# Sampling stage: products over whole row and column groups, and the group mean subtracted after PSUM

**Profile.** One profiled execution on the slowest core, in us unless ns is written; L12 is line 12 of the kernel. 1 busy time (PEld: TensorE's weight loads), 2 busy tenths in 40 slices (PEclk: granted clock), 3 DMA queues, 4 the chain that ended last, 5 costly groups with the idle time before them and its releaser, 6 DMA issues. The chain is left out here.

```text
span 1440.9 us, 27748 instructions; the slowest of 8 cores (1435.1 to 1440.9 us)
## 1 busy us (share of the span) xinstructions
PE 1316.7 (91%) x10686; PEld 738.2 (51%) x10686; DVE 996.1 (69%) x1930; ACT 813.4 (56%) x1409; POOL 237.7 (16%) x268
## 2 busy tenths in 40 slices
PE   3499955999999999999988889999999999989999
PEld 2377743777777777777755123333333333323444
DVE  5544435777777777777745789889898798823663
ACT  2333323766666666666645126666666666676552
POOL 4701113232323232222212400000000000000000
PEclk9655557999999999999988659999999999999999
DMA  9222459767676767676504500000000000001000
GB/s 304 115 102 101 192 163 223 188 147 183 152 185 150 187 148 178 156 176 159 128 7 113 155 0 1 6 1 6 7 1 7 1 18 18 1 6 28 6 6 12
DMA packets 114317, 134.74 MB, mean 94 GB/s; under 512 B 24243, under 2 KB 111711, under 8 KB 112775
## 3 DMA queue, kind: packets, MB, share of 16 engines
q1 hardware_dynamic: 113322, 132.21, 34.5%
q10 hardware_dynamic: 864, 0.77, 0.2%
HBM read 42.22 MB, written 24.49 MB: 46 GB/s over the span
## 5 line engine op out<-in xcount | busy, mean ns | idle before, releaser
L1622 DVE TENSOR_REDUCE maxima_of_parts<-max_ps 128x1 f32<-128x448 f32 x686 | 383.8, 617 | 51.7 <-PE max_ps L1480 44.7
L1678 ACT ACTIVATE weights<-s_ps 128x768 f32<-128x768 f32 (+1 forms) x400 | 308.7, 823 | 147.4 <-PE s_ps L1495 146.9
L958 DVE CUSTOM_DVE_ANT_1 minus_logits<-logits_ps,bias_table 128x784 f32<-128x784 f32 x196 | 189.9, 970 | 78.6 <-PE logits_ps L836 78.6
L1480 PE MATMUL max_ps<-k_stack,q_stack 96*128 96x448 bf16 (+1 forms) x728 | 237.0, 378 | 3.1 <-DVE maxima_of_parts L1622 2.9
L1067 ACT ACTIVATE probs<-minus_logits,minus_max 128x784 f32<-128x784 f32 x196 | 185.6, 947 | 88.2 <-DVE minus_max L958 88.2
L1495 PE MATMUL s_ps<-q_stack,k_stack 99*128 99x384 bf16 (+1 forms) x800 | 197.7, 334 | 6.7 <-ACT weights L1678 5.9
L1508 PE MATMUL sums_ps<-weights,values 128*32 128x384 f32 (+1 forms) x1600 | 175.8, 511 | 0.7 <-ACT weights L1678 0.3
L716 DVE COPY probs_turned<-turned_ps 128x512 f32<-128x512 f32 x196 | 135.3, 690 | 49.1 <-PE turned_ps L860 49.1
L860 PE MATMUL turned_ps<-identity_w,probs 128*128 128x128 f32 x1176 | 163.6, 275 | 1.3 <-ACT probs L1067 0.9
L1480 PEld LDWEIGHTS max_ps<-k_stack,q_stack 96*128 96x128 bf16 (+1 forms) x728 | 66.6, 97 | 170.2 <-DVE maxima_of_parts L1622 133.2
L860 PEld LDWEIGHTS turned_ps<-identity_w,probs 128*128 128x128 f32 x1176 | 133.6, 141 | 32.3 <-issue 23.7
(11 more groups left out here) (220 smaller groups left out, 1523.3 us busy)
## 6 DMA issues: line engine op xcount, KB each, us to landing
k_window_stack<-k_window_parts SPq DMA_DIRECT2D x294, 196.0 KB, 4.1
scratch_samples<-samples_sb SPq DMA_DIRECT2D x5, 3528.0 KB, 11.6
samp<-scratch_samples SPq DMA_DIRECT2D x49, 360.0 KB, 3.1
bias_table<-in_bias_table SPq DMA_DIRECT2D x1, 5408.0 KB, 34.5
q_window_stack<-scratch_qw_parts SPq DMA_DIRECT2D x42, 112.0 KB, 3.9
k_stack<-w SPq DMA_DIRECT2D x42, 112.0 KB, 2.3
patch<-in_patches SPq DMA_DIRECT2D x3, 1152.0 KB, 17.4
scratch_qw_parts<-q_window_parts SPq DMA_DIRECT2D x1, 2352.0 KB, 7.2
```

The source lines that it names most:

```text
L958: dve.tensor_tensor_reduce(out=logit[:, g].rearrange("p (h r c) -> p h r c", h=2, c=RS), in0=wide_bank("logits", n, g)[:, :, 0:HS].rearran ...
L1480: last = pe.matmul(bank[size * place_of:size * place_of + size, 0:ROWT], qs[u][0:KD, j, first:first + size], ks[u][0:KD, j, keys], start=T ...
L1622: dve.tensor_reduce(most[:, half, i, kc:kc + 1], bank[:, 0:ROWT], AX.X, ALU.max).then_inc(max_out, 1)
L1678: act.activation(prob[:, k % RING, :, 0:width], sps[s % 2][:, :, 0:width], ACT.Exp, scale=float(HC ** -0.5)).then_inc(weights_ok, 1)
```

**Starting point.**

- time, median of 3: 1442.37 us (1442.11 to 1443.36)
- the profiled execution: 1442.65 us, span 1440.9 us
- spans of the 8 cores: 1435.1 to 1440.9 us
- mean granted TensorE clock of the cores: 0.904 to 0.906
- busy PE / DVE / ACT / POOL: 91% / 69% / 56% / 16%
- PE sums (`samples_ps`), first and last start: 69.0 and 200.2 us
- loading of `bias_table`, 5408 KB: 34.5 us to landing

**Computes.**

```python
x = x + conv_ref(_gn(x), ...)           # _gn: (v - mean) / sqrt(var + 1e-5), 32 groups
o = gelu(bn(dw3(dw2(dw1(conv1x1(x, Wq, bq))))))
o = conv1x1(o, off_w)                   # 49 windows x 784 places x 2
off = tanh(o) * ranges * 2.0
gy, gx = places(off + grid)
samp = gather(y0, x0, (1-wy)*(1-wx)) + gather(y0, x0+1, (1-wy)*wx) \
     + gather(y0+1, x0, wy*(1-wx)) + gather(y0+1, x0+1, wy*wx)    # zero outside the image
k, v = conv1x1(samp, Wk, bk), conv1x1(samp, Wv, bv)
# attention of each window over its 784 samples, projection, then
# a transformer block (attention over 3136 tokens, 8 experts)
```

**Modification.** The mean is put into the patches where they lie beyond the image (in the rows of taps outside the image, by 32 small transfers from `mean_rows`) and is subtracted from the samples as they leave PSUM, on ScalarE and DVE, together with the scaling. GpSimd's subtraction is gone, and GpSimd spreads the third shot of every set, from the first on. `mean_rows` is made earlier in `prepare`. The mask no longer differs between sets, `select` has 128 rows in place of 36, the offsets' product has 128 columns of weights in place of 36 (the ones behind the 36 belong to later places), and the sums take 32 rows in place of 27. `bias_table` is loaded through ScalarE's queue in place of SyncE's.

```diff
--- before.py
+++ after.py
@@ -44,6 +44,7 @@
 STORE = PER * SET
 FULL = NS // STORE
 LEFT_OVER = NS - FULL * STORE
+OFFSETS = (SETS - 1) * SET + C
 STORES = FULL + 1
 
 TERMS = ((0, 0), (0, 1), (0, 2), (1, 0), (1, 1), (2, 0))
@@ -150,7 +151,7 @@
         bias_scaled = sems("bias_scaled")
         diag_ok, conv_mm, conv_out = sems("diag_ok"), sems("conv_mm"), sems("conv_out")
         features_zeroed = sems("features_zeroed")
-        rows_mm, rows_out, feat_ready = sems("rows_mm"), sems("rows_out"), sems("feat_ready")
+        rows_mm, feat_ready = sems("rows_mm"), sems("feat_ready")
         FIRST = 4
         PARAMS = 5
 
@@ -177,7 +178,7 @@
                 for dst, src in ((gmat, d["group_mean"]), (ident, d["identity"])):
                     sp.dma_start(dst[:], src).then_inc(consts_in, DMA)
                 front.load(sp, d)
-                sp.dma_start(kept.bias[:], d["bias_table"]).then_inc(kept.bias_in, DMA)
+                front.load_means(sp)
                 sp.wait_ge(third_part, BY_DVE)
                 sp.wait_ge(third_by_dve, WH - BY_DVE)
                 sp.dma_start(d["qw_parts"].rearrange("p c t -> c p t"), parts[:]).then_inc(front.q_stored, DMA)
@@ -249,7 +250,10 @@
                 dve.wait_ge(consts_in, 2 * DMA)
                 step(dve.tensor_scalar(diag[:], ident[:], group[:, 0:1], None, ALU.mult))
                 assert count[0] == TO_DIAG
-
+                dve.tensor_copy(front.mean[:], group[:, 0:1])
+                dve.tensor_scalar(front.minus[:], group[:, 0:1], front.rstd[:, 0:1], -1.0, ALU.mult, ALU.mult)
+                dve.wait_ge(rows_mm, 1)
+                dve.tensor_copy(front.mean_rows[:], gps[:, 512 - C:]).then_inc(front.mean_ok, 1)
 
                 dve.wait_ge(zeroed, 3)
 
@@ -273,8 +277,6 @@
                 dve.tensor_copy(c2[:, 1:, 1:], conv_ps(RS // 2, RS // 2)).then_inc(conv_out, 1)
                 for i in range(BY_DVE, WH):
                     third(dve, i, third_by_dve)
-                dve.wait_ge(rows_mm, 1)
-                dve.tensor_copy(front.mean_rows[:], qps[:, 0, 0:C]).then_inc(rows_out, 1)
 
             @block.scalar
             def _(act):
@@ -282,6 +284,7 @@
                 for dst, src in ((wq[:], d["wq_t"]), (small[:, 0:1], d["bq"]), (small[:, 1:2], d["gamma"]),
                                  (small[:, 2:3], d["beta"]), (taps[:], d["conv_taps"])):
                     act.dma_start(dst, src).then_inc(params_in, DMA)
+                act.dma_start(kept.bias[:], d["bias_table"]).then_inc(kept.bias_in, DMA)
                 act.wait_ge(dve_done, TO_VAR)
                 act.activation(std[:], var[:], ACT.Sqrt).then_inc(gn_sqrt, 1)
                 act.wait_ge(zeroed, 3)
@@ -333,12 +336,11 @@
                     last.then_inc(conv_mm, 1)
 
                 pe.wait_ge(dve_done, TO_DIAG)
+                pe.wait_ge(ones_set, 1)
+                pe.matmul(gps[:, 512 - C:], ones[:], diag[:], start=True, stop=True).then_inc(rows_mm, 1)
                 pe.wait_ge(q_padded, WH)
+                pe.wait_ge(front.mean_ok, 1)
                 convolve(0, qpad, PE_ROWS, RS - PE_ROWS, RS)
-                pe.wait_ge(ones_set, 1)
-
-                pe.wait_ge(q_kept, 1)
-                pe.matmul(qps[:, 0, 0:C], ones[:], diag[:], start=True, stop=True).then_inc(rows_mm, 1)
                 pe.wait_ge(conv_out, 1)
                 convolve(1, c1, 0, RS // 2, RS // 2)
                 pe.wait_ge(conv_out, 2)
@@ -355,12 +357,15 @@
         m = Memory(nc, stack)
         self.by_group = m.sb("features_by_group", [C, GROUPS, NW])
         self.mean_rows = m.sb("mean_rows", [C, C])
+        self.mean_ok = sems("mean_rows_ok")
+        self.mean = m.sb("gn_mean", [C, 1])
         self.rstd = m.sb("gn_rstd", [C, 1])
-        self.mask = m.sb("own_sample", [C, SETS, SHOTS, SC])
+        self.minus = m.sb("gn_minus_mean_by_std", [C, 1])
+        self.mask = m.sb("own_sample", [C, SC])
         self.tap_offsets = m.sb("tap_offsets", [C, 2])
         self.patch = m.sb("patch", [C, SETS, SHOTS, C])
-        self.offw = m.sb("off_w_t", [C, 2, SETS * SET])
-        self.select = m.sb("select_sample", [SET, SHOTS, C])
+        self.offw = m.sb("off_w_t", [C, 2, OFFSETS])
+        self.select = m.sb("select_sample", [C, SHOTS, C])
 
         self.q_parts = m.sb("q_window_parts", [C, 3, PIX], BF16)
         self.q_stored = sems("qw_stored")
@@ -380,6 +385,32 @@
         for i in range(self.PIECES):
             sp.dma_start(self.patch[:, self.piece(i)], d["patches"][:, self.piece(i)]).then_inc(self.patch_in[i], DMA)
 
+    def beyond(self):
+
+        yield from ((0, slice(32 * r, 32 * r + 3 * SC), slice(0, SHOTS)) for r in range(RS // (SHOTS * SC)))
+        for s in [RS - 1, *range(0, NS, RS)]:
+            q, i = divmod(s, SET)
+            r, k, j = i // (SHOTS * SC), i // SC % SHOTS, i % SC
+            step = SC if s == RS - 1 else 3 * SC
+            first = 32 * r + j + (step if s == 0 else 0)
+            yield q, slice(first, 32 * r + j + 2 * step + 1, step), slice(k, k + 1)
+
+    def patch_count(self, i):
+
+        return DMA * (1 + sum(self.piece_of(q) == i for q, _, _ in self.beyond()))
+
+    def load_means(self, sp):
+
+        sp.wait_ge(self.mean_ok, 1)
+        waited = set()
+        for q, rows, shots in self.beyond():
+            i = self.piece_of(q)
+            if i not in waited:
+                sp.wait_ge(self.patch_in[i], DMA)
+                waited.add(i)
+            n, count = len(range(*rows.indices(C))), shots.stop - shots.start
+            sp.dma_start(self.patch[rows, q, shots], self.mean_rows[0:n].unsqueeze(1).to_broadcast([n, count, C])).then_inc(self.patch_in[i], DMA)
+
 
 def sample(nc, d, kept, front, sems):
 
@@ -392,20 +423,19 @@
         m = Memory(nc, stack)
         QW = GROUPS * NW
         RING, CONSTS = 3, 4
-        POOL_FROM = 4
+        POOL_FROM = 0
         HALVES = 2
         coef = m.sb("coef", [C, RING, SHOTS, GROUPS, NW])
         shift = m.sb("shift", [C, 2, 2, SHOTS * QW])
         spread = m.sb("spread", [C, RING, SHOTS, GROUPS, NW, SC])
         out_sb = m.sb("samples_sb", [C, 2, NW, STORE])
-        tanhs = m.sb("offset_tanh", [SET, 2, 2 * QW])
-        ops = [m.ps(f"off_ps{u}", [SET, 512]) for u in range(2)]
+        tanhs = m.sb("offset_tanh", [C, 2, 2 * QW])
+        ops = [m.ps(f"off_ps{u}", [C, 512]) for u in range(2)]
         wide = m.ps("off_of_taps_ps", [C, 4, 256])
         sps = [m.ps(f"samples_ps{r}", [C, 512]) for r in range(TILES)]
 
         off_mm, tanh_done, select_mm, abs_done = sems("off_mm"), sems("tanh_done"), sems("select_mm"), sems("abs_done")
         hat_done, coef_ok = sems("hat_done"), sems("coef_ok")
-        patch_ok = sems("patch_ok")
         spread_dve, spread_pool = sems("spread_dve"), sems("spread_pool")
         half_mm, act_out, dve_out = sems("half_mm"), sems("samples_out_act"), sems("samples_out_dve")
         stored = [sems(f"samples_stored{u}") for u in range(2)]
@@ -424,7 +454,7 @@
             eng.wait_ge(coef_ok, q + 1)
             shape = [C, QW, SC]
             weights = coef[:, q % RING, k].rearrange("p g w -> p (g w)").unsqueeze(2).to_broadcast(shape)
-            mask = front.mask[:, q, k].unsqueeze(1).to_broadcast(shape)
+            mask = front.mask[:].unsqueeze(1).to_broadcast(shape)
             eng.tensor_tensor(spread[:, q % RING, k].rearrange("p g w s -> p (g w) s"), weights, mask, ALU.mult).then_inc(done, 1)
 
         def move_out(eng, copy, q, r, done):
@@ -454,17 +484,7 @@
 
             @block.gpsimd
             def _(pool):
-
-                def centre(i):
-                    pool.wait_ge(front.patch_in[i], DMA)
-                    patches = front.patch[:, front.piece(i)].rearrange("p q k c -> p (q k) c")
-                    count = SHOTS * (front.FIRST_SETS[i + 1] - front.FIRST_SETS[i])
-                    pool.tensor_tensor(patches, patches, front.mean_rows[:].unsqueeze(1).to_broadcast([C, count, C]),
-                                       ALU.subtract).then_inc(patch_ok, 1)
-
                 pool.wait_ge(front.consts_in, CONSTS * DMA)
-                for i in range(front.PIECES):
-                    centre(i)
                 for q in range(POOL_FROM, SETS):
                     spread_shot(pool, q, SHOTS - 1, spread_pool)
 
@@ -474,7 +494,7 @@
                     if q >= 2:
                         pe.wait_ge(tanh_done, q - 1)
                     for comp in range(2):
-                        last = pe.matmul(ops[q % 2][:, QW * comp:QW * comp + QW], front.offw[:, comp, SET * q:SET * q + SET],
+                        last = pe.matmul(ops[q % 2][:, QW * comp:QW * comp + QW], front.offw[:, comp, SET * q:SET * q + C],
                                          front.by_group[:].rearrange("p g n -> p (g n)"), start=True, stop=True)
                     last.then_inc(off_mm, 1)
 
@@ -488,7 +508,7 @@
 
                 def sums(q, half):
                     if half == 0:
-                        pe.wait_ge(patch_ok, front.piece_of(q) + 1)
```

(16 more changed lines are left out.)

**Outcome.** The kernel now needs 3.8% less time.

The changed kernel takes 1388.74 us (1387.08 to 1388.95, 4 runs), against 1442.76 us; the ratio is 0.9623, with a 95% interval of 0.9606 to 0.964. It is 54 us faster. Times given for several runs are medians of all of them; ratios and intervals leave out the runs in which the cores of one die were slowed.

What follows compares the result with a forecast made beforehand. The prediction took TensorE at half clock to set the sampling stage's pace. From 1442.4 us it took 12 for the earlier start and 49 for faster sums, giving 1381 us, 8 times in 10 between 1371 and 1405.

Steps and rivals of the forecast that it cites:

- The rise of the clock that was forecast: Sampling stage: TensorE's granted clock, 0.50 (1.2 GHz), was expected to rise soon after the stage begins, to twice that.
- all products fill more of the array: Sampling stage: fuller products (before: 27 rows by 64 columns, 36 rows, or 36 columns) would raise the clock; gain 49 us.
- This gives 12 us whatever the clock does: Start of sums: without GpSimd's 18.86 us subtraction they start near 57 us in place of 69.00, gaining 12 us.
- cost nothing: Preparation: small transfers start near 25 us, behind nothing the sums wait for early, so they add 0 us.
- A set at 3.8 us: Sampling stage: one set falls from 6.41 us to 3.2 at twice the clock, plus about 0.6 for gaps and weight loading.
- its 83 us: Sampling stage: the stretch of sums after the change, taken as 22 sets of 3.8 us.
- the 132 us: Sampling stage: the stretch of sums before the change, expected to become about 83 us, a gain of 49 us.
- The way to the other side: Sampling: clock stays 0.50, 0.6 us more per set eats the 12 us, ending near 1444; within 0.2% 0.04, slower 0.04.

**Why the prediction came close, and the steps of it that failed.**

**Main cause.** The rise of the clock that was forecast is what brought the gain, but it hangs on more than the forecast said. The kernel went from 1442.8 to 1388.7 us because TensorE's granted clock in the sampling stage went from 0.50 (1.2 GHz) to 1.00 (2.4 GHz). TensorE sets the pace there, and a set of samples went from 6.41 to 3.63 us; the stretch of sums went from 131.2 to 77.1 us, which is the whole gain. Two parts of the change are both needed for it, the wider selection and offsets and the gone subtraction of the mean. With selection and offsets put back to 36 rows and 36 columns the kernel took 1443.4 us. The kernel before with all the widths changed, and GpSimd's subtraction kept, took 1448.2 us. The same without the subtraction, the mean being left in the samples, took 1376.8 us.

**That the clock rises because "all products fill more of the array"** was right for selection and offsets, and it was the larger part of the forecast. It was wrong in what it counted among the causes: putting the sums back from 32 to 27 rows changed nothing (1388.7 us). Which of selection and offsets is needed, or whether both are, was not tried; nor was whether they have to be wide only ahead of the first sums or through the whole stage.

**"This gives 12 us whatever the clock does"**, said of the gone subtraction, failed twice. Its direct gain did not arrive: the sums started at 69.5 us in place of 69.0. The gain itself was real, since with the widths, without the subtraction and with the preparation left as it was they started at 55.1 us; the new preparation used it up. And the larger effect of the gone subtraction was on the clock, which the prediction took for independent of it: with the subtraction, TensorE rests about 12 us between the first selections and the first sums, the clock falls back, and the stage's mix of products did not bring it up again for 50 us or more on any core of the profiled run. A pause of 11.85 us put into the changed kernel raised it to 1456.0 us, 67 us more, over five times its own length.

**That the 32 small transfers of the mean into the patches "cost nothing"** is where half of the missing 12 us went. The prediction judged them by what the sums wait for; what costs is issuing them. The 32 issues of 0.64 us (median) fill 22.6 us of SyncE's queue, and the preparation cannot end before them. Without them the kernel took 1381.7 us, 7.0 us less, and its sums started at 63.2 us in place of 69.5. They were also forecast to start near 25 us and started at 38.1, because SyncE waits 24.8 us for the patches to land. The bias table's load now runs beside the patches' in another queue: with it there, in the run without the small transfers, the patches took 33.5 to 35.5 us from issue to landing (slowest core), and before, with the load behind them in the same queue, 11.7 to 19.7 us. That this load is the reason is argued and was not tried by itself. The wider weights are not the reason: in the kernel before, with the widths and without the subtraction, the patches took 12.0 to 18.9 us.

The other half is DVE's share of the first convolution, which takes 14.5 us in the changed preparation and 5.9 in the one of before; TensorE waits 9.4 us for it. The kernel before, wide and without the subtraction, is 4.9 us faster than the changed kernel without the small transfers, and its sums start at 55.1 us against 63.2. These steps of DVE run beside GpSimd's work on the queries, and a step takes 1217 ns (median) where it took 450. The Trainium skill's page "GPSIMD Engine Reference" (1. Specifications) lists GpSimd's SBUF interfaces as shared with VectorE; that fits, and also that DVE's product of the coefficients took 5.18 us beside the subtraction and 0.47 us without. GpSimd's work ran beside these steps before as well, but there GpSimd was the one that was slow: one of its operations took 3.94 us, against a median of 1.04. What in the new order made DVE the one that waits is open.

**A set at 3.8 us** was near: 3.63 us, so the gaps and the wider loading of weights came to 0.4 us on top of half of 6.41, and not 0.6. Over 22 sets that is about 4 us. The sum itself did not count alike: its 83 us are 22 full sets, but the 132 us they were taken from have shorter sets at their end (22 full sets of 6.41 us would be 141). The shorter sets bring the sums after to 77.1 us. The account of the forecast, 12 for the start and 49 for the sums, became 0 and 54. The error of the start was 12 us and that of the sums 5 the other way; that they nearly cancel, so that 1381 us was only 8 us off, was luck.

**The way to the other side** (the clock stays low and the offsets' weights load longer) is what the widths alone did in the kernel before: 1448.2 us, with 6.7 us a set on the slowest core, 0.3 us more than before and not 0.6. The changed kernel was one pause of TensorE away from it.

The Trainium skill's page "TensorE: Matmul & The Clock Gate" (Part 1) says that "the default state is throttled, and activity releases the throttle". In its first half the traces agree: after a rest of 9 to 13 us the clock was 0.50 each time (in the changed kernel ahead of the first offsets, in the kernel before with the widths ahead of the sums). Taken as busy time alone, the second half is not borne out: with the widths alone TensorE was busy 20.00 of 20.00 us, stretch after stretch, at 0.50.

**What to carry to other kernels.**

Where TensorE is busy through a stage at half clock, see what its products fill of the array, and try the cheap padding first where it adds most (here 36 to 128 rows or columns did it, and 27 to 32 rows nothing); then see that a dense stretch of such products runs straight into the stage. A rest of TensorE at the start of a stage can cost many times its length, so read the granted clock around each wait, core by core. And count small transfers by their issues: some tens of them in one queue hold up whatever is issued, or ends, behind them.

**What the runs showed of the hardware.**

- The same sequence of products ran at 1.2 GHz or at 2.4 GHz by what came just before it. In the changed kernel it took 3.63 us a set and 77.1 us in all; behind a pause of 11.85 us it took, on the slowest core, 6.7 us a set and 137.1 us in all. TensorE was busy 20 of 20 us in the middle of both.
- When the clock comes back from there is not the same on the cores of one run: with the widths alone, in the profiled run, one core had it before 140 us and six not at 180, and the spans lay 37 us apart (1409.2 to 1446.5); in another run they lay 57 us apart (1388.1 to 1445.3). With the added pause they lay 45 us apart (1410.0 to 1454.6). In the changed kernel the spans are 1380.8 to 1386.8. What decides it is open.
- The move out of PSUM with the mean subtracted costs a little more on both engines: a median of 760 ns on ScalarE against 668, and 734 ns on DVE against 677. It is not on the path: a set takes 3.63 us with it, and 3.63 us too in the kernel before with the widths and without any subtraction.
